# A graph network on one core: the capacity check beside the layers, edge ranges from static neighbourhoods, weights and degrees inside the first strip

## The chip, the core and the metric

The kernel runs on one core of a Trainium2 chip. The metric is device time in microseconds (us), the median of several executions. The kernel before took 2136.1 us (three runs, 2135.03 to 2141.7). The engines: TensorE (PE; its weight loads stand apart as PEld), VectorE (DVE), ScalarE (ACT), GpSimd (POOL) and SyncE (SP), which issues the plain DMAs. Indirect gathers are issued by POOL.

## The reference

6250 nodes with 256 features, and a list of 106,250 directed edges (`src`, `dst`) that is sorted by `dst`. Four layers of one form follow each other:

```python
def _sage_conv(x, src, dst, Wl, bl, Wr, num_nodes):
    msg = x[src]
    agg = jax.ops.segment_sum(msg, dst, num_segments=num_nodes)
    deg = jax.ops.segment_sum(jnp.ones((src.shape[0],), x.dtype), dst, num_segments=num_nodes)
    mean = agg / jnp.maximum(deg, 1.0)[:, None]
    return jnp.einsum('nd,od->no', mean, Wl) + bl + jnp.einsum('nd,od->no', x, Wr)
```

Layer 0 works on relu(norm(x) * gamma + beta), and its result is added to x and normalised. Layers 1 to 3 run on that, with a relu between them; their result is added to it and normalised again.

## The kernel before

Every value is held as two float16 parts (a high part and the rest), scaled by powers of two that are worked out from bounds on weights and features. 6272 padded nodes make NT = 49 tiles of 128.

**Two ways of summing neighbours.** The first 30 tiles (15 strips of 256 nodes) are summed densely: a 0/1 matrix A, 128 x 49 x 256 per strip, is multiplied with all features (`aggregate`, 4 matmuls for each of the 49 feature tiles). A is counted from the edges: 64 groups of 4 nodes per strip; for two groups at a time DVE makes one-hot vectors (`hot`: `f_hot_key`, `f_hot_lo`), PE multiplies them (`count`, into `f_ps_build`), and ACT copies the counts to A (`keep`, `f_a`). In layer 0 strip s+1 is counted while strip s is summed, and A is stored to DRAM; layers 1 to 3 load it, one 3 MB strip at a time. The other 19 tiles are gathered: for each of 327 chunks of 128 edges POOL fetches the source rows (`f_msg`, a ring of 19 buffers), DVE makes a one-hot of the target (`hot_chunk`), PE multiplies (`add_chunk`, `f_ps_gather`).

**The order of the work.** A layer is 15 x 49 = 735 slots. In each slot every engine runs its own list in a fixed order: PE an `aggregate`, a chunk in about every second slot (from slot 28 on), two `count`s or one, and a `project` where a tile's sums are ready; DVE the `hot`s of the slot, the steps of earlier jobs, and `hot_chunk`s. At the start of layers 1 to 3 POOL waits until all features of the layer before are stored.

**Ahead of the first strip** stands a block of its own, `find_windows`. DVE and ACT count, for each of 14 columns of 112 node groups, how many of the 831 rows of 128 edges begin below the group's first node (L491, L435); POOL fetches that row (L420, 14 gathers); DVE counts inside it (L502, L503); POOL fetches 128 edges from there (L426, 14 gathers); DVE cuts them into a key and a low part (L520 to L525), PE and ACT transpose these. Between, DVE works out the weights' bounds (with row sums by PE, L205) and splits all weights in two (L267, L269), and normalises the 49 tiles of x in 7 batches (L281 to L315, with ACT at L290 and L302). At the end DVE counts each node's degree (L530, L531), sums the degrees, and compares the sum with the number of edges: the check that no group has more than 128 edges and no chunk falls outside its window (`dense`).

Then every engine loads `dense` into a register and branches: to the fast path (`Fast`), or to a slow general one. The fast path first sends the degrees through DRAM to turn them (L1400, L1404), scales them (L1320 to L1324), and counts the first strip's A (64 groups) with nothing else beside it; then slot 0 begins.

## Time and profile before

| | |
|---|---|
| profiled execution | 2141.67 us, span 2139.9 us |
| the three runs | 2135.03, 2136.1, 2141.7 us |
| PE busy | 1909.3 us, 89% of the span |
| DVE, ACT, POOL busy | 1104.2 us (52%), 470.3 us (22%), 1314.6 us (61%) |
| first matmul of the first strip | 207.57 us |
| mean granted TensorE clock | 0.952 |

The profiled execution has the time of the slowest of the three runs. A row of the timeline gives the start and the length of an instruction (or of several of one kind that stand together, `x7`), the engine, the line, and what it writes and reads; in brackets how long the engine sat idle before it and what ended that. Rows of the chain of waits give the work that the end was waiting for.

### The profile page before, as it was taken

How to read it: one execution, taken by the hardware profiler on the slowest of the kernel's cores; microseconds unless marked ns; L12 is line 12 of the kernel's file. 1: busy time of each engine (PE TensorE's matmuls, PEld its weight loads, DVE VectorE, ACT ScalarE, POOL GpSimd, SP SyncE). 2: the span in 40 equal slices, each digit the busy share in tenths (PEclk: the TensorE clock that was granted, in tenths of full speed). 3: DMA queues.
4: the chain of work that ended last, by engine and by line, in shares of the span. 5: the costliest groups of instructions: out<-in, count | busy, mean ns of one | idle time of the engine just before them, and what ended most of it. 6: DMA issues, size and time to landing. Idle time of an engine off the chain costs nothing.

```text
span 2139.9 us, 54030 instructions
## 1 busy us (share of the span) xinstructions
PE 1909.3 (89%) x22342; PEld 1703.3 (80%) x22342; DVE 1104.2 (52%) x3869; ACT 470.3 (22%) x966; POOL 1314.6 (61%) x1348
## 2 busy tenths in 40 slices
PE   1004999999999989999999989999999899999998
PEld 1001888888888878999999979999999789999997
DVE  6885777778778533333343323333333234444444
ACT  3223545455545300000000100100011001111111
POOL 3303566666666237777777177777775377777771
PEclk8555999999999999999999999999999999999999
DMA  4524465565656555666666456666666467766771
GB/s 140 172 86 104 168 220 185 186 233 182 236 181 226 211 198 194 240 238 214 208 244 243 159 184 236 240 227 207 229 241 209 175 205 252 248 225 232 261 254 58
DMA packets 144385, 436.09 MB, mean 204 GB/s; under 512 B 36096, under 2 KB 92800, under 8 KB 136208
## 3 DMA queue, kind: packets, MB, share of 16 engines
q1 hardware_dynamic: 80240, 258.68, 32.5%
q0 software_dynamic: 63904, 173.94, 26.5%
q8 instruction: 183, 3.00, 0.6%
q14 instruction: 58, 0.48, 0.1%
HBM read 343.67 MB, written 88.83 MB: 202 GB/s over the span
## 4 chain that ended last, share of the span: by engine, by line
PE 81%; DVE 4%; DMA 3%; POOL 1%; issue 1%; ACT 1%; SPq 0%; DVEq 0%; ACTq 0%
PE f_ps_agg L1059 55%; PE f_ps_proj L1028 12%; PE f_ps_gather L1047 8%; PE f_ps_build L1002 4%; PE f_ps_root L1012 2%; DMA f_msg<-h_dram,chunk_src 1%; POOL f_msg L1179 1%; DMA f_res<-in_x_dram 1%; ACT f_a L1114 1%; DVE f_hot_key L1201 1%; DVE f_hot_lo L1204 1%; DMA h_dram<-hp 0%; DVE f_y L1230 0%; DMA f_deg_n<-f_deg_dram 0%; DVE f_y L1236 0%
## 5 line engine op out<-in xcount | busy, mean ns | idle before, releaser
L1179 POOL DMA_INDIRECT f_msg<-h_dram,chunk_src x1308 | 1277.8, 977 | 725.4 <-issue 342.1
L1059 PE MATMUL f_ps_agg<-f_a,hp 128*128 128x256 f16 x11760 | 1541.1, 273 | 0.6 <-ACT f_a L1114 0.6
L1059 PEld LDWEIGHTS f_ps_agg<-f_a,hp 128*128 128x128 f16 x11760 | 1054.1, 98 | 104.2 <-ACT f_a L1114 1.0
L1212 DVE TENSOR_SCALAR f_hot_dst<-iota,chunk_dst 128x82 f16<-128x82 f16 (+38 forms) x1308 | 325.6, 262 | 341.3 <-PE f_ps_gather L1047 331.5
L1047 PE MATMUL f_ps_gather<-f_hot_dst,f_msg 128*128 128x83 f16 (+40 forms) x6432 | 397.7, 187 | 26.3 <-DMA f_msg<-h_dram,chunk_src 18.9
L1047 PEld LDWEIGHTS f_ps_gather<-f_hot_dst,f_msg 128*128 128x128 f16 x6432 | 356.2, 97 | 57.5 <-issue 33.3
L1114 ACT ACTIVATE f_a<-f_ps_build 128x392 f16<-128x392 f32 x480 | 238.0, 498 | 283.2 <-PE f_ps_build L1002 271.2
L1230 DVE SCALAR_TENSOR_TENSOR f_y<-f_ps_proj,f_c_sum,vec 128x256 f32<-128x256 f32 x196 | 94.5, 482 | 332.9 <-PE f_ps_proj L1028 332.6
L1123 ACT ACTIVATE f_root_t<-f_ps_root 128x512 f16<-128x512 f32 x196 | 116.5, 595 | 565.2 <-PE f_ps_root L1012 561.0
L1002 PE MATMUL f_ps_build<-f_hot_key,f_hot_lo 128*128 128x196 f16 x960 | 202.1, 257 | 34.4 <-DVE f_hot_lo L1204 28.8
L1201 DVE TENSOR_TENSOR f_hot_key<-iota_wide,key_t 128x392 f16<-128x392 f16 x480 | 170.4, 355 | 13.0 <-PE f_ps_build L1002 11.2
L1028 PE MATMUL f_ps_proj<-f_w,f_root_t 128*128 128x256 f16 x1176 | 161.1, 273 | 0.0
L1002 PEld LDWEIGHTS f_ps_build<-f_hot_key,f_hot_lo 128*128 128x128 f16 x960 | 90.8, 99 | 71.2 <-ACT f_a L1114 27.8
L1136 ACT ACTIVATE f_sums_t<-f_ps_agg 128x512 f16<-128x512 f32 x60 | 35.8, 597 | 492.2 <-PE f_ps_agg L1059 492.1
L1204 DVE TENSOR_TENSOR f_hot_lo<-iota_wide,lo_t 128x256 f16<-128x256 f16 x480 | 137.1, 286 | 0.0
L1028 PEld LDWEIGHTS f_ps_proj<-f_w,f_root_t 128*128 128x128 f16 x1176 | 115.4, 98 | 13.6
L1028 PE MATMUL f_ps_proj<-f_w,f_sums_t 128*128 128x256 f16 x720 | 98.9, 274 | 6.0 <-DVE f_y L1236 4.5
L1294 DVE SCALAR_TENSOR_TENSOR f_sums_t<-f_ps_agg,f_sums_t 128x512 f16<-128x512 f32 x60 | 41.4, 690 | 105.9 <-ACT f_sums_t L1136 105.9
L1236 DVE SCALAR_TENSOR_TENSOR f_y<-f_ps_proj,c_root,f_y 128x256 f32<-128x256 f32 x196 | 94.1, 480 | 3.1
L1028 PEld LDWEIGHTS f_ps_proj<-f_w,f_sums_t 128*128 128x128 f16 x720 | 70.4, 98 | 15.1 <-DVE f_y L1236 5.1
L1012 PE MATMUL f_ps_root<-ident,hp 128*128 128x128 f16 x784 | 75.9, 219 | 0.0
L456 PE MATMUL w_ps<-ident,w_lo 112*128 112x112 f32 x9 | 1.9, 400 | 80.3 <-DVE w_lo L521 80.3
(111 smaller groups left out, 768.8 us busy)
## 6 DMA issues: line engine op xcount, KB each, us to landing
f_a<-f_a_dram SPq DMA_DIRECT2D x45, 3136.0 KB
f_a_dram<-f_a SPq DMA_DIRECT2D x15, 3136.0 KB
f_msg<-h_dram,chunk_src POOLq DMA_INDIRECT x1308
h_dram<-hp SPq DMA_DIRECT2D x147, 128.0 KB
hp<-in_x_dram SPq DMA_DIRECT2D x7, 896.0 KB, 5.6
h_dram<-hp SPq DMA_DIRECT2D x7, 896.0 KB
f_res<-in_x_dram SPq DMA_DIRECT2D x49, 128.0 KB
f_x_dram<-f_res SPq DMA_DIRECT2D x49, 128.0 KB
```

The lines of the kernel that those rows point to most:

```text
L1002: nc.tensor.matmul(self.ps_build[:, g // 2 % 2, (g % 2) * KW:(g % 2 + 1) * KW], self.hot_lo[:, n // BATCH % HOTS, :, g % BATCH], self.hot_ ...
L1012: last = nc.tensor.matmul(self.ps_root[:, part, k, :], self.hp[:, job.layer % 2, job.tile, part, k * P:(k + 1) * P], sh.ident16[:], start= ...
L1028: last = nc.tensor.matmul(self.ps_proj[:, side, :], own[:, part, k, :], self.w[:, job.layer % 2, w_part, side, k, :], start=(i == 0 and k ...
L1047: last = nc.tensor.matmul(self.ps_gather[:, (layer * PAIRS + p) % 2, k, a:b], self.msg[:, m % RING, part * D + k * P:part * D + (k + 1) * ...
L1059: last = nc.tensor.matmul(self.ps_agg[:, strip.slot, k, :], self.hp[:, strip.layer % 2, h, part, k * P:(k + 1) * P], self.a_sb[:, strip.sl ...
L1114: nc.scalar.activation(self.a_sb[:, strip.slot, :, 2 * GD * j:2 * GD * (j + 1)], self.ps_build[:, j % 2, 0:2 * KW].rearrange("p (d h) -> p ...
L1123: nc.scalar.activation(self.root_t[:, job.even], self.ps_root[:], ACT.Copy).then_inc(self.root_out, 1)
L1179: pool.indirect_dma_start(out=self.msg[:, m % RING, :], out_offset=None, in_=self.h_dram[layer], in_offset=bass.IndirectOffsetOnAxis(ap=sh ...
L1201: nc.vector.tensor_tensor(self.hot_key[:, slot], sh.iota_wide[:], sh.key_t[:, n:n + BATCH].unsqueeze(1).to_broadcast([P, KW, BATCH]), ALU. ...
L1204: nc.vector.tensor_tensor(self.hot_lo[:, slot], sh.iota_wide[:, 0:P], sh.lo_t[:, n:n + BATCH].unsqueeze(1).to_broadcast([P, P, BATCH]), AL ...
L1212: nc.vector.tensor_scalar(self.hot_dst[:, m % HOT_RING, 0:CHUNK_WIDTH[c]], sh.iota[:, 0:CHUNK_WIDTH[c]], sh.chunk_dst[:, c:c + 1], None, A ...
L1230: nc.vector.scalar_tensor_tensor(out=y, in0=self.ps_proj[:, 0, :], scalar=self.c_sum[:, layer, job.tile:job.tile + 1], in1=vec[:, layer, : ...
```

## The change

- **One block.** The block `find_windows` and the branch before the layers go. What it did is now the beginning of each engine's list in the fast path (`Prep`), and a part of it stands in the 49 slots of the first strip (`late`, `weights_high`, `count_from`, `place_degrees`, `check_totals`). The check's result is computed there too. Each engine loads it (`redo`) and branches after the last layer, to the general path or past it.
- **Edge ranges.** Each group gets, from the host's arrays, 96 values of `dst` at every 16th edge around the place where it would start if edges were spread evenly. One comparison and one sum over these give the start of its 128 edges; the first set of gathers and the counting inside a row go. The groups are now 13 columns of 128; 8 columns are fetched first (strips), 5 later (these serve the degrees alone).
- **Batches of x.** All 7 are loaded without waits into buffers of their own. DVE's loop over them also holds the cutting of the edges and the first strip's one-hots in two halves; the high part is now made by ACT (Relu).
- **First strip.** Its A is counted in the prologue, half at a time. Slots 0 to 48 hold: the weights' scales, the split of the weights (high part by ACT, rest by DVE), the degrees (65 small matmuls at slot 22, 16 at slot 27, DVE at 24 and 29), and the check.
- **Chunks** begin at slot 60 in layer 0 and slot 36 in layers 1 to 3 (28 before) and end where they did; the ring has 17 buffers (19 before), as POOL's first gather waits for the weights' split, which uses the same memory. Projections of gathered tiles are sorted 10 slots earlier among the jobs.

On DVE, the list ahead of slot 0 ended like this before (degrees, check, and the fast path's first rows):

```order
L315 SCALAR_TENSOR_TENSOR hp<-hp 128x7x256
L530 TENSOR_SCALAR w_row_dst<-w_rel 112x1792
L531 TENSOR_REDUCE deg<-w_row_dst 112x14
...
L542 TENSOR_SCALAR w_both<-w_ps 1x2
L543 TENSOR_TENSOR dense<-w_both 1x1
L381 UNCONDITIONAL_BRANCH
L1448 UNCONDITIONAL_BRANCH
L1450 TENSOR_LOAD dense
```

and ends like this now (L1421 compares keys for the degrees, L1397 is the rest of a batch of x, L607 the first one-hot of slot 0, which is for strip 1):

```order
L1397 SCALAR_TENSOR_TENSOR f_hp<-f_hp 128x7x256
L1421 TENSOR_SCALAR f_hp<-key_t 128x1664 x5
L1388 TENSOR_TENSOR f_hp<-f_hp,f_res 128x1792
L1392 TENSOR_TENSOR f_hp<-f_hp,f_res 128x1792
L1397 SCALAR_TENSOR_TENSOR f_hp<-f_hp 128x7x256 x2
L607 TENSOR_TENSOR f_hot_key<-iota_wide,key_t 128x392
```

No count of degrees, no check and no branch stands there any more; the last two batches of x stand directly ahead of slot 0.

On DVE, slots 29 to 33 of the first strip hold, between the one-hots (L607, L610), the degrees (L1512 to L1519), the weights' rests (L1501) and the check's sums (L1522 to L1526):

```order
L1512 COPY f_deg_all<-f_ps_proj 128x4x13
L1514 TENSOR_REDUCE p_total<-f_deg_all 128x1
L1515 TENSOR_REDUCE p_total<-f_deg_all 128x1
L1516 TENSOR_SCALAR f_deg_all<-f_deg_all 128x49
L1517 RECIPROCAL f_deg_all<-f_deg_all 128x49
L1519 TENSOR_SCALAR f_c_sum<-f_deg_all,f_c_root 128x49 x4
L607 TENSOR_TENSOR f_hot_key<-iota_wide,key_t 128x392
L610 TENSOR_TENSOR f_hot_lo<-iota_wide,lo_t 128x256
L1501 SCALAR_TENSOR_TENSOR f_hp<-f_msg,p_w_scale,f_hp 128x1024
L1522 TENSOR_TENSOR f_y<-chunk_dst,f_root_t 128x327
```

Before, only one-hots stood in these slots.

On PE the list ahead of the first strip's matmuls (L674) is now this (L1208 are transposes of the edges, L584 the counts for A, L1226 the weights' row sums):

```order
L1208 MATMUL f_ps_gather<-ident,f_a 128x128 x8
L1208 MATMUL f_ps_root<-ident,f_a 128x128 x4
L1208 MATMUL f_ps_proj<-ident,f_a 128x128 x4
L584 MATMUL f_ps_build<-f_hot_key,f_hot_lo 128x196 x32
L1226 MATMUL f_ps_gather<-f_hp,ones 128x256 x16
L584 MATMUL f_ps_build<-f_hot_key,f_hot_lo 128x196 x32
L1208 MATMUL f_ps_root<-ident,f_a 128x128 x4
L1208 MATMUL f_ps_proj<-ident,f_a 128x128
L674 MATMUL f_ps_agg<-f_a,f_hp 128x256 x4
L584 MATMUL f_ps_build<-f_hot_key,f_hot_lo 128x196
```

Slot 0 is the row L674 with the count of strip 1 (L584) behind it, which needs the first one-hot of DVE's slot 0.

The core of the diff:

```diff
-CHUNKS_FROM, CHUNKS_TO = 28, SLOTS - 22
+CHUNKS_FROM, CHUNKS_TO = [60] + [36] * (LAYERS - 1), SLOTS - 22
...
-RING = 19
+RING = 17
...
+        prep.gpsimd(pool)
+        pool.wait_ge(prep.chunks_in, 64)
+        pool.wait_ge(prep.w_lo, LAYERS)
...
+                if strip.q == 0 and i % PT == 0:
+                    pe.wait_ge(prep.x_pieces, i // PT + 1)
+                if strip.q == 0 and i == DEGREES_AT[0]:
+                    prep.count_from(pe)
+                if strip.q == 0 and i == DEGREES_AT[1]:
+                    prep.place_degrees(pe)
...
+                if strip.q == 0:
+                    prep.late(dve, i)
...
+    def gpsimd(self, pool):
...
+        pool.wait_ge(self.starts_ready, 1)
+        for c in range(WC):
+            part, i = c // WC1, c % WC1
+            pool.indirect_dma_start(
+                out=self.window[part][:, i, :], out_offset=None, in_=self.edges.rearrange("n (t o) -> (n t) o", o=1),
+                in_offset=bass.IndirectOffsetOnAxis(ap=self.start_i[:, c:c + 1].bitcast(U32), axis=0)
+            ).then_inc(self.windows_in[part], 16)
...
+        self.copies = 0
+        act.wait_ge(self.made, 2)
+        for it in range(BATCHES + 1):
+            if it < BATCHES:
+                deviations(it)
+            if it > 0:
+                high(it - 1)
+            if it < BATCHES:
+                norm(it)
+            if it == 2:
+                copy(0, sh.lo_t, 0, 4)
...
+            if it == 3:
+                act.wait_ge(self.weights_in, 16)
+                nc.scalar.activation(self.w_abs, self.w_all, ACT.Abs).then_inc(self.abs_done, 1)
+                for j in range(SG // 4):
+                    fast.keep(act, Strip(0, 0), j)
+            if it == 4:
+                for j in range(SG // 4, SG // 2):
+                    fast.keep(act, Strip(0, 0), j)
+            if it == 6:
+                copy(2, sh.key_t, 8, 4)
+                copy(3, sh.key_t, 12, 1)
...
+        def find_starts():
+            dve.wait_ge(self.heads_in, 32)
+            dve.wait_ge(self.made, 1)
+            link(nc.vector.tensor_tensor(self.below, self.heads_t, wide(self.first_dst[:], WC, NEAR), ALU.is_lt))
+            link(nc.vector.tensor_reduce(self.start_f[:], self.below, AX_X, ALU.add))
...
+        find_starts()
+        first_scale()
+        for it in range(BATCHES + 2):
+            if it < BATCHES:
+                moments(it)
+            if 1 <= it <= BATCHES:
+                scale_and_add(it - 1)
+            if it < BATCHES:
+                factors(it)
+            if it >= 2:
+                low(it - 2)
+            if it == 1:
+                windows(0)
+            if it == 3:
+                dve.wait_ge(self.made, 9)
+                dve.wait_ge(self.copied, 4)
+                for g in range(SG // 2):
+                    fast.hot(dve, Strip(0, 0), g)
+            if it == 4:
+                for g in range(SG // 2, SG):
+                    fast.hot(dve, Strip(0, 0), g)
+            if it == 5:
+                windows(1)
+            if it == 6:
+                compare()
...
+    def late(self, dve, slot):
...
+        if slot in (16, 20, 30, 33):
+            layer = (16, 20, 30, 33).index(slot)
+            dve.wait_ge(self.w_hi, layer + 1)
...
+        if slot == 24:
+            dve.wait_ge(self.counts_done, 1)
...
+        if slot == 29:
+            dve.wait_ge(self.deg_done, 1)
...
+            with pe.If(pe.value_load(sh.redo[:], min_val=0, max_val=1)):
                 other["tensor"](pe)
```

## Rows read from the trace of the kernel before

**Rows 1.** The page, span in 40 slices of 53.5 us, busy tenths.

```profile
PE   1004999999999989999999989999999899999998
PEclk8555999999999999999999999999999999999999
```

**Rows 2.** Timeline, 0 to 110 us: start, length, engine, line, tiles, idle before.

```profile
4.36 0.70 DVE L484 CAST w_heads_f<-w_heads_i 112x831 f32<-112x831 int32 x1 [4.36 <-DMA w_heads_i<-in_heads_dram]
...
18.91 2.89 POOL L420 DMA_INDIRECT w_row_dst<-in_dst_rows_dram,w_row_i  x1 [14.29 <-DVE w_row_i L495]
...
22.10 0.94 POOL L420 DMA_INDIRECT w_row_dst<-in_dst_rows_dram,w_row_i  x1 [0.31 <-issue]
...
65.00 2.02 DVE L502 TENSOR_TENSOR w_rel<-w_row_dst,w_first_dst 112x1792 f32<-112x1792 int32 x1
...
70.39 1.28 DVE L269 SCALAR_TENSOR_TENSOR hp<-hp,p_w_scale 128x1024 f16<-128x1024 f32 x1
...
72.88 1.80 POOL L426 DMA_INDIRECT w_window<-in_edges_dram,w_start_i  x1 [0.30 <-issue]
...
80.33 0.58 DVE L285 BATCH_NORM_AGGREGATE p_mv<-p_stats 128x2 f32<-128x6 f32 x7
...
81.59 2.38 DVE L281 BATCH_NORM_STATS2 p_stats<-hp 128x6 f32<-128x256 f32 x7
81.71 3.55 ACT L302 ACTIVATE hp<-hp,p_shift,p_rstd 128x256 f32<-128x256 f32 x7 [0.47 <-DVE p_shift L295]
...
85.85 1.99 DVE L312 TENSOR_TENSOR hp<-hp,vec 128x1792 f32<-128x1792 f32 x1
...
108.31 1.09 DVE L520 TENSOR_SCALAR w_low_bits<-w_window 112x1792 int32<-112x1792 int32 x1
```

**Rows 3.** Timeline, 170 to 208 us: the check, the branch, A's first strip.

```profile
170.42 0.15 DVE L543 TENSOR_TENSOR dense<-w_both 1x1 int32<-1x1 f32 x1
171.97 0.34 SPq L1347 DMA_DIRECT2D f_w<-w_dram  x1
...
189.40 0.35 DVE L1201 TENSOR_TENSOR f_hot_key<-iota_wide,key_t 128x392 f16<-128x392 f16 x1
...
189.88 0.35 DVE L1201 TENSOR_TENSOR f_hot_key<-iota_wide,key_t 128x392 f16<-128x392 f16 x1
...
190.08 17.43 ACT L1114 ACTIVATE f_a<-f_ps_build 128x392 f16<-128x392 f32 x32 [41.99 <-PE f_ps_build L1002]
...
207.57 1.03 PE L1059 MATMUL f_ps_agg<-f_a,hp 128*128 128x256 f16 x4 [0.59 <-ACT f_a L1114]
```

**Rows 4.** Chain of waits, 171 to 215 us: start, length, what.

```profile
172.35 6.70 DMA f_deg_dram<-deg
...
179.06 7.58 DMA f_deg_n<-f_deg_dram
...
208.77 0.85 PE f_ps_agg L1059 x4
...
214.29 0.44 PE f_ps_agg L1059 x4
```

**Rows 5.** Line L1136, ACT's copy of a strip's sums: shortest/median/longest ns, first and last start.

```profile
L1136 ACT ACTIVATE f_sums_t<-f_ps_agg x60: 597/597/598, 238.9 to 2127.5; 128x512 f16<-128x512 f32 x60
```

**Rows 6.** PE's timeline, waits at the starts of layers 1 and 3.

```profile
777.74 0.24 PE L1047 MATMUL f_ps_gather<-f_hot_dst,f_msg 128*128 128x1 f16 x4 [4.22 <-issue]
...
800.88 0.44 PE L1047 MATMUL f_ps_gather<-f_hot_dst,f_msg 128*128 128x84 f16 x4 [5.37 <-DMA f_msg<-h_dram,chunk_src]
...
1687.69 0.24 PE L1047 MATMUL f_ps_gather<-f_hot_dst,f_msg 128*128 128x1 f16 x4 [1.84 <-issue]
```

**Rows 7.** The page, costliest groups: count, busy us, mean ns, idle before.

```profile
L1179 POOL DMA_INDIRECT f_msg<-h_dram,chunk_src x1308 | 1277.8, 977 | 725.4 <-issue 342.1
...
L1047 PE MATMUL f_ps_gather<-f_hot_dst,f_msg 128*128 128x83 f16 (+40 forms) x6432 | 397.7, 187 | 26.3 <-DMA f_msg<-h_dram,chunk_src 18.9
```

**Rows 8.** DMA issues: count, KB each, median us to landing.

```profile
w_heads_i<-in_heads_dram SPq DMA_DIRECT2D x1, 363.6 KB, 3.5
...
w_window<-in_edges_dram,w_start_i POOLq DMA_INDIRECT x14, 6.5
```

More of the change, by code:

```diff
@@ L30 @@
 SG = SW // GD
-GP = 112
-GC = NG // GP
-GW = -(-NS * SG // GP)
+WC = -(-NG // P)
+WC1 = -(-NS * SG // P)
+STEP = 16
+NEAR = 96
 SPREAD = 4.0
@@ L1073, in body @@
                     turn(JOB_AT[now - TURN_AT])
-                for c in chunks_at(slot):
+                for c in chunks_at(layer, slot):
                     add_chunk(layer, c)
@@ L1090, in body @@
                     for g in groups_at(i):
-                        count(strip.next(), g)
-        for g in range(SG):
-            count(Strip(0, 0), g)
+                        self.count(pe, strip.next(), g)
+        prep.tensor(pe)
         for layer in range(LAYERS):
@@ L1159, in body @@
                         if g % 2:
-                            keep(strip.next(), g // 2)
-        for j in range(SG // 2):
-            keep(Strip(0, 0), j)
+                            self.keep(act, strip.next(), g // 2)
+        prep.scalar(act)
         for layer in range(LAYERS):
@@ L1263, in first_part @@
             def first_part():
+                if layer == 0 and job.tile in range(W_TILES.start, W_TILES.stop):
+                    dve.wait_ge(prep.w_out, 16)
                 if job.norm:
@@ L1419, in build @@
+def build(nc, x, heads, edges, chunks, plan, starts, weights, vectors, out):
     with ExitStack() as ctx:
@@ L1423, in build, with _ @@
         with ExitStack() as part:
[L1424 to L1428 removed]
+            other = general(nc, Mem(nc, part, ctx), sh, x, edges, weights, vectors, out)
+        fast = Fast(nc, mem, sh, x, out)
+        prep = Prep(nc, mem, sh, fast, x, heads, edges, chunks, plan, starts, weights, vectors)
+        with nc.Block() as block:
+            @block.tensor
+            def _(pe):
+                fast.tensor(pe, prep)
+            @block.scalar
+            def _(act):
+                fast.scalar(act, prep)
+            @block.vector
+            def _(dve):
+                fast.vector(dve, prep)
+            @block.gpsimd
+            def _(pool):
+                fast.gpsimd(pool, prep)
+            @block.sync
+            def _(sp):
+                fast.sync(sp, prep)
         block = ctx.enter_context(nc.Block())
@@ L1441, in _ @@
         def _(act):
-            dense = act.value_load(sh.dense[:], min_val=0, max_val=1)
-            with act.If(dense):
-                fast.scalar(act)
-            with act.Else():
+            with act.If(act.value_load(sh.redo[:], min_val=0, max_val=1)):
                 other["scalar"](act)
```

1012 lines of the change are left out of this document (518 added, 494 removed).

## The prediction

> **What bounds the kernel now.** I read the page's slices first. PE does almost nothing in the first four (to 214 us) and is nearly full in the rest, at the full granted clock after a short climb [rows 1]. So the time has four parts: when the first strip starts, what that strip costs more than a full PE would, the waits at the starts of layers 1 to 3, and the end. The first matmul of the first strip stands at 207.57 us [rows 3]; the copy of its sums, which waits for its last matmul, at 238.9 us, and that of the last strip at 2127.5 us [rows 5]. Between those two, 1888.6 us for 59 strips, PE's only notable idle time is 26.3 us ahead of gathered matmuls, 18.9 of it for `f_msg` [rows 7]; the waits stand where a layer begins, 4.22, 5.37 and 1.84 us being the larger shown [rows 6]. POOL is idle 725 us ahead of its gathers [rows 7]: not a bound.
>
> Ahead of 207.57 the timeline shows a relay: heads landed at 4.36 us, the first set of gathers from 18.91, counting at 65.00, weights split at 70.39, the second set of gathers around 72.88, batches of x about 81 on, cutting at 108.31 [rows 2]; then the check (170.42), the branch (first DMA after it 171.97) [rows 3], the degrees' way through DRAM, 6.70 and 7.58 us in the chain of waits [rows 4], and the first A, 17.43 us on ACT for 32 copies [rows 3].
>
> **The change part by part.**
>
> *The prologue.* All its work now hangs on one DVE list, so I add that up, with the waits for others. The heads are 128 x 1248 words, 639 KB, against 363.6 KB in 3.5 us [rows 8]: landed at about 5.4 us (4.4 to 6.9 by scaling the start too). A comparison and a sum over 1248 at 1.13 ns a column (2.02 us for 1792, L502 [rows 2]) are 2 x 1.41, with four small steps of 0.2: starts known at 9.0. POOL: hand-over 0.6, first gather 2.9, seven more at 0.94 + 0.31 = 1.25: the last issued at 21.3; landing 6.5 [rows 8]: 27.8. DVE meanwhile does the bounds of gamma and beta (2.6), batch 0's moments and half of the next round, until about 23.5, then waits 4.3. Cutting 1024 columns: two operations at 1.15 (L502's rate) and three at 0.62 (L520, 1.09 for 1792 [rows 2]) = 4.2: at 32.1 done.
>
> A full round of the batch loop: statistics 2.38 and 0.58, scale and add 2 x 1.99 (L312), the rest of the low part another 2.0 by the same size, some 0.7 of small steps: 9.6 us [rows 2]. The high part left DVE: ACT does norm 3.55 [rows 2] and Relu, 2.1 us at the rate of L1136 (597 ns for 512 [rows 5]). As that rate holds a fixed start, I take four fifths of it for long operations, 1.7. That and the square root make 5.6 in a round: less than 9.6, so hidden. Round 2 ends at 41.7, round 3 at 51.2. Its 16 pairs of one-hots then follow ACT's copies at 17.43/32 = 0.545 us [rows 3], and ACT first has to finish Relu, norm and an Abs of 4096 (3.8; 4.8 by the whole rate): about 57.7. So 64.7, of it 5.9 waiting. Round 4: 74.2; second half, after ACT's norm: 84.1. Round 5 and 640 columns of the other windows: 94.9. Round 6: 104.4; the comparison for the degrees waits for ACT's copies until 108.3 and takes 2.8 (five of 1664 in f16, half of L520's rate; 5.1 at that rate): 111.1. Last scale, add and low: 117.2; the last low part: 119.3; the first one-hot of slot 0: **120 us**. PE's own list is free at about 97, but the count for strip 1 behind the first matmuls needs that one-hot. Lower bound: DVE's busy time alone, 97 us, and 5.4 for the heads, with some waits left: 108. Upper: 130, every wait doubled. Where 207.57 stood, now 120: **-87.6**. This holds the deleted round trip of the degrees (14.3), check and branch (1.4), and the 17.4 of the first A, which now lies beside the batches. If its cover were gone, the 17.4 would come back.
>
> *The first strip.* It took 238.9 - 207.57 = 31.3 us, about five of its 49 groups at the lower of the clock's levels (0.85 against 0.44 us [rows 4]). PE gets 65 matmuls of one column (0.062 us each by the gathers' 397.7/6432 [rows 7]: 4.0) and 16 small ones, 0.9: 27.3 + 2.8 + 4.9 = 35. DVE gets beside its one-hots (32 x 0.48 [rows 3] = 15.2) some 17 us: four rests of weights at 1.28 [rows 2] 5.2, scales 5.5, degrees 2.6, counts and check about 3. Together 33, less than PE's 35, but not evenly: slot 29 waits for the degrees' matmuls and has then 6.9 us in five slots where PE has 2.8, and slot 24 waits for 65 counts. That leaves some 5.5 of stall, and 1.5 around it: **42 us, +10.7** (33 if all is hidden, +2; 46 if slots 1 to 12 stall too, +15).
>
> *Chunks.* Ten that stood in strip 0 move to later strips of layer 0 at about 0.10 us of PE: **+1.0** (0 to 2).
>
> *Starts of layers 1 to 3.* The first chunk comes eight slots later, eight times 0.48 us or 3.9. Layer 1's wait of 4.22 goes almost whole and with it the slower matmuls behind it, 6 together; layer 3's 1.84 goes, with smaller ones behind it: 3. The second wait (5.37) stands 23 us into the layer, where the program has the 3 MB load of the next strip's A in flight, and that load is issued where it was: I take the gather as late behind it, and the wait stays. **-9**, all three layers (0 to -26, the whole idle time).
>
> *The end.* Barrier, load of `redo` and branch stand behind the last store now. The check, load and branch took 170.57 to 171.97, 1.4 us [rows 3]: **+1.5** (0 to +5, as nothing of before shows a branch past a long stretch that is taken, and a page of DMA latency, 6.7 [rows 4], would be far).
>
> At nothing: the ring of 17 (17 x 1.25 = 21 us of gathers in flight against a landing of 6.5; if landings grow past 21, POOL waits), the order of jobs, POOL's wait for the weights' split (over before slot 60), the stores of x.
>
> The Trainium skill ("Runtime: NRT & Kernel Launch", section "Instruction fetch mechanics") says that a taken branch whose target is not among the pages at hand forces a fetch before the engine goes on. By it the end may cost several us over 1.5; no row of before shows a taken branch at the end, the 1.4 us being a branch of the fast path.
>
> **Sum.** -87.6 + 10.7 + 1.0 - 9 + 1.5 = -83.4. The profiled execution took 2141.67, the slowest of the three shown; it would become 2058.3. The median is 2136.1, so I predict 2136.1 - 83.4 = 2052.7, **2053 us**.
>
> **Rivals.**
>
> *A. All waits for gathers vanish.* For: eight slots (3.9 us) are close to the second wait's 5.37. Against: if the load holds that gather back, it does so wherever the first chunk stands. Then -26 in place of -9: 2036.
>
> *B. The windows land behind x and the weights.* Nothing holds back the 8.3 MB of x and weights any more; before, a batch waited for the one two before it. If a gather's packets queue behind them, the windows come at about 49 us, not 27.8, +21: 2074. For: PE waited 5.37 us for a chunk's gather while a load of 3 MB was in flight [rows 6]. Against: the 6.5 of before was measured with two batches in flight.
>
> A gather took 1.80 us right behind the weights' split on DVE, against 0.94 elsewhere [rows 2]; on the eight gathers that would be at most 8 x 0.86 = 7 us, which lies inside the upper bound of 130. The Trainium skill ("SBUF — State Buffer", section "Who interferes with whom") says that some modes of DVE's copies and scalar operations hold the port that GpSimd uses, for writing descriptors too. That one slow gather agrees with it; by the rule the time could be up to 2060.
>
> *C. Strip 0 doesn't hide its new work.* If the 17 us of DVE and the weights' copies on ACT come one after another, the strip takes 55 rather than 42: 2066.
>
> *D. POOL becomes the bound (slower).* Chunks now take slots 36 to 713 for 327, 2.07 slots of 1888.6/59/49 = 0.65 us, 1.35 us each; POOL issues one in 1.25. If landings outgrow the 17 buffers, the pitch becomes landing time over 17: to lose the 83 us on 981 gathers it needs 1.35 + 0.085 = 1.44 us each, a landing of 24 us. From there on the kernel is slower than before: 2137 to 2160, say 2145. For: 17 is less than 19, and POOL's idle time has 342 us of issue. Against: PE waited for `f_msg` only 18.9 us in all, and the median row of landings is 6.5.
>
> **How the numbers follow.** Forecast 0.55 (2040 to 2066), A 0.17, B 0.15, C 0.10, D 0.03. The range for 8 in 10 takes in A's and B's times and the prologue's bounds of -12 and +10 with the strip's -9 and +4: **2033 to 2080**. A measurement of this kernel tells 0.3%, 6.4 us, from no change. Only D is not faster, and it falls mostly beyond that: faster 0.96, same 0.01, slower 0.03.
>
> **What would show it.** The first count of slot 0 at 120 us, after a first matmul near 97; windows landed at 28 and DVE's wait for them about 4 us; waits of DVE's one-hots for PE in rounds 3 and 4, 6 us; the first copy of sums at 162; stalls of PE in slots 24 to 33; at the starts of layers 1 and 3 one wait of about 5 us left each; some 1.5 us between the last store and the end. Wrong would be: DVE idle for `window` until 40 us or more (B), the first strip over 50 us (C), gathers that PE waits for through a whole layer (D), none at all (A).

## The result and the profile after

The changed kernel took 2055.6 us (median of four runs, 2053.59 to 2058.89) against 2136.7 for the kernel before in the same job: a ratio of 0.9618, 95% interval 0.9597 to 0.9639, 81.1 us less. The forecast was 2053 us, 83.4 less. The profiled execution took 2053.59 us with a span of 2051.8, 88.1 less than the profiled one of before; it had the lowest time of its four and the one of before the highest of its own, and that explains the larger difference. The parts below are differences between these two traces.

The page's slices after, PE's busy tenths and its granted clock (51.3 us a slice), against [rows 1]:

```profile
PE   0469999999999799999999899999999999999998
PEclk9789999999999999999999999999999999999999
```

PE is full from the fourth slice (154 us) on instead of the fifth (214). The copy of a strip's sums, which stood at 238.9 and 2127.5 us [rows 5], is now L748, in the view of one line:

```profile
L748 ACT ACTIVATE f_sums_t<-f_ps_agg x60: 597/597/598, 154.6 to 2038.7; 128x512 f16<-128x512 f32 x60
```

The same copies at the ends of layers 0, 1 and 2, from ACT's timeline of before (L1136) and after (L748):

```profile
758.48 0.60 ACT L1136 ACTIVATE f_sums_t<-f_ps_agg 128x512 f16<-128x512 f32 x1 [1.15 <-PE f_ps_agg L1059]
...
1217.32 0.60 ACT L1136 ACTIVATE f_sums_t<-f_ps_agg 128x512 f16<-128x512 f32 x1 [1.15 <-PE f_ps_agg L1059]
...
1670.82 0.60 ACT L1136 ACTIVATE f_sums_t<-f_ps_agg 128x512 f16<-128x512 f32 x1 [1.15 <-PE f_ps_agg L1059]
```

```profile
680.84 0.60 ACT L748 ACTIVATE f_sums_t<-f_ps_agg 128x512 f16<-128x512 f32 x1 [1.15 <-PE f_ps_agg L674]
...
1136.40 0.60 ACT L748 ACTIVATE f_sums_t<-f_ps_agg 128x512 f16<-128x512 f32 x1 [1.15 <-PE f_ps_agg L674]
...
1587.97 0.60 ACT L748 ACTIVATE f_sums_t<-f_ps_agg 128x512 f16<-128x512 f32 x1 [1.15 <-PE f_ps_agg L674]
```

From these and the start of the first strip the five terms of the sum follow:

| part | before, us | after, us | measured | forecast |
|---|---|---|---|---|
| to the first strip's start (after: PE's restart) | 207.57 | 114.96 | -92.6 | -87.6 |
| first strip, to the copy of its sums | 31.3 | 39.6 | +8.3 | +10.7 |
| rest of layer 0 | 519.6 | 526.2 | +6.6 | +1.0 |
| layers 1 to 3, to the last copy | 1369.1 | 1357.9 | -11.2 | -9 |
| last copy to the end of the span | 12.4 | 13.1 | +0.7 | +1.5 |
| sum | | | -88.1 | -83.4 |

The forecast was near because its large term held; the rest of layer 0 is the one that missed. That the sum lies so close is partly luck: the five terms are off by -5.0, -2.4, +5.6, -2.2 and -0.8 us, and the one that came out dearer hides part of the others.

Stretches of one trace can differ by some us from those of another kernel that runs the same program there. Five kernels of the experiments change layers 1 to 3 alone (chunks from 28, 52 and 56, and two edits of a load of A). Their rest of layer 0 takes 526.5 to 530.6 us, and the changed kernel's 526.2 is below all of them; their start lies within 0.5 us of its 114.96, their first strip takes 39.6 to 42.1 us. So the miss in the rest of layer 0 is +6.6 to +11.0 against the one trace of before.

**The prologue.** Timeline, the instructions of DVE, POOL and PE on which the term rests; in brackets how long the engine was idle before one and what ended that:

```profile
8.24 0.17 DVE L1350 CAST p_start_i<-p_start_f 128x13 int32<-128x13 f32 x1
...
8.70 1.11 POOL L1178 DMA_INDIRECT f_a<-in_edges_dram,p_start_i  x1 [6.47 <-DVE p_start_i L1350]
...
24.53 0.69 DVE L1408 TENSOR_SCALAR f_a<-f_a 128x1024 int32<-128x1024 int32 x1 [0.43 <-DMA f_a<-in_edges_dram,p_start_i]
...
36.10 0.17 DVE L1382 SCALAR_TENSOR_TENSOR p_shift<-p_mv,p_rstd 128x7 f32<-128x7 f32 x1
...
54.90 0.36 DVE L607 TENSOR_TENSOR f_hot_key<-iota_wide,key_t 128x392 f16<-128x392 f16 x1 [4.57 <-PE f_ps_build L584]
...
73.20 0.36 DVE L607 TENSOR_TENSOR f_hot_key<-iota_wide,key_t 128x392 f16<-128x392 f16 x1 [0.90 <-PE f_ps_build L584]
...
89.95 1.06 PE L674 MATMUL f_ps_agg<-f_a,f_hp 128*128 128x256 f16 x4
...
99.90 16.18 POOL L1199 TENSOR_SCALAR_AFFINE_SELECT f_hp<-f_hp 128x128 f16<-128x128 f16 x16
...
101.49 4.08 DVE L1421 TENSOR_SCALAR f_hp<-key_t 128x1664 f16<-128x1664 f16 x5 [3.60 <-ACT key_t L1268]
...
113.89 0.52 DVE L607 TENSOR_TENSOR f_hot_key<-iota_wide,key_t 128x392 f16<-128x392 f16 x1
...
114.96 0.32 PE L584 MATMUL f_ps_build<-f_hot_key,f_hot_lo 128*128 128x196 f16 x1 [23.95 <-DVE f_hot_lo L610]
```

PE runs its first four matmuls at 89.95 and then stands for 23.95 us until DVE's first one-hot of slot 0, as foreseen. DVE itself is seldom idle ahead of that one-hot: behind its first instruction 4.57 and 3.60 us are its two longest waits, 0.90 one of the short ones. Its busy time up to there is 96.3 us.

**The first strip.** PE's timeline, 115 to 145 us:

```profile
115.08 1.05 PE L674 MATMUL f_ps_agg<-f_a,f_hp 128*128 128x256 f16 x4
...
119.95 0.60 PE L674 MATMUL f_ps_agg<-f_a,f_hp 128*128 128x256 f16 x4
...
131.96 1.76 PE L1242 MATMUL f_ps_proj<-p_one,f_hp 128*128 128x1 f16 x65
...
137.41 0.26 PE L584 MATMUL f_ps_build<-f_hot_key,f_hot_lo 128*128 128x196 f16 x1 [0.96 <-ACT f_a L595]
...
141.41 0.25 PE L584 MATMUL f_ps_build<-f_hot_key,f_hot_lo 128*128 128x196 f16 x1 [1.15 <-DVE f_hot_lo L610]
...
144.74 0.25 PE L584 MATMUL f_ps_build<-f_hot_key,f_hot_lo 128*128 128x196 f16 x1 [2.13 <-DVE f_hot_lo L610]
```

About five groups run at the lower level of the clock, the one at 89.95 among them (1.05 against 0.60 us for one; granted 0.50 from 115 to 119, and 1.00 from 120 on). The 65 counts take 1.76 us, and the two larger stalls stand where DVE has its rows for the degrees.

**Layer 0's fourth strip.** Timeline of SP, ACT, DVE and PE; the store of A (3 MB) and the residual rows of x:

```profile
222.88 0.32 SPq L936 DMA_DIRECT2D f_a_dram<-f_a  x1
223.24 2.96 SPq L954 DMA_DIRECT2D f_res<-in_x_dram  x3
...
224.11 0.60 ACT L748 ACTIVATE f_sums_t<-f_ps_agg 128x512 f16<-128x512 f32 x1 [1.26 <-PE f_ps_agg L674]
...
236.32 0.42 DVE L841 TENSOR_TENSOR f_y<-f_y,f_res 128x256 f32<-128x256 f32 x1 [4.88 <-DMA f_res<-in_x_dram]
...
237.52 0.25 PE L584 MATMUL f_ps_build<-f_hot_key,f_hot_lo 128*128 128x196 f16 x1 [3.10 <-DVE f_hot_lo L610]
...
268.70 0.60 ACT L748 ACTIVATE f_sums_t<-f_ps_agg 128x512 f16<-128x512 f32 x1 [1.33 <-PE f_ps_agg L674]
```

Three loads of 128 KB are issued right behind the store, and DVE gets the first of them 13 us later, with PE behind DVE. The kernel before had no such wait in this strip.

**Starts of layers 1 to 3.** PE's timeline, the longest wait of each layer and the one ahead of layer 1's first chunk, against [rows 6]; behind it the gathered matmuls in the page's costliest groups, against [rows 7]:

```profile
700.87 0.24 PE L662 MATMUL f_ps_gather<-f_hot_dst,f_msg 128*128 128x1 f16 x4 [1.50 <-issue]
...
718.04 0.39 PE L662 MATMUL f_ps_gather<-f_hot_dst,f_msg 128*128 128x69 f16 x4 [5.98 <-DMA f_msg<-f_h_dram,chunk_src]
...
1171.01 0.41 PE L662 MATMUL f_ps_gather<-f_hot_dst,f_msg 128*128 128x76 f16 x4 [4.43 <-DMA f_msg<-f_h_dram,chunk_src]
...
1621.80 0.44 PE L662 MATMUL f_ps_gather<-f_hot_dst,f_msg 128*128 128x84 f16 x4 [2.76 <-DMA f_msg<-f_h_dram,chunk_src]
```

```profile
L662 PE MATMUL f_ps_gather<-f_hot_dst,f_msg 128*128 128x83 f16 (+40 forms) x6432 | 397.6, 187 | 18.2 <-DMA f_msg<-f_h_dram,chunk_src 16.7
```

The waits ahead of the first chunks shrank, those some 17 us later stayed, and PE's idle time ahead of gathers went from 26.3 to 18.2 us. By ACT's copies the first strips of the three layers together went from 93.6 to 79.0 us and the second from 107.0 to 107.3; the other 39 took 3.1 us more, as chunks moved into them.

### The profile page after: what moved, and what is told of

Read it like the earlier page. It is cut to its first block, busy times and chain, and to the rows that moved or that the text cites. A ratio compares the mean times of both kernels' runs of the same rounds, so it can differ in the third digit from the quotient of the medians.

```text
span 2051.8 us, 54180 instructions
## 1 busy us (share of the span) xinstructions
PE 1908.0 (93%) x22424; PEld 1704.6 (83%) x22424; DVE 1058.7 (52%) x3845; ACT 473.9 (23%) x949; POOL 1311.6 (64%) x1351
## 4 chain that ended last, share of the span: by engine, by line
PE 83%; DVE 8%; DMA 5%; ACT 2%; issue 1%; POOL 1%; SPq 0%; DVEq 0%; ACTq 0%
PE f_ps_agg L674 57%; PE f_ps_proj L643 12%; PE f_ps_gather L662 8%; PE f_ps_build L584 4%; DMA f_res<-in_x_dram 2%; PE f_ps_root L623 2%; DMA f_msg<-f_h_dram,chunk_src 2%; DVE f_hot_key L607 1%; DVE f_hot_lo L610 1%; ACT f_a L595 1%; ACT f_hp L1280 1%; DMA f_res<-f_x_dram 1%; DVE f_hp L1388 1%; DVE f_hp L1392 0%; DVE p_stats L1371 0%
## 5 line engine op out<-in xcount | busy, mean ns | idle before, releaser
L797 POOL DMA_INDIRECT f_msg<-f_h_dram,chunk_src x1308 | 1275.9, 975 | 617.2 <-issue 298.1
L674 PE MATMUL f_ps_agg<-f_a,f_hp 128*128 128x256 f16 x11760 | 1538.1, 273 | 0.0
L674 PEld LDWEIGHTS f_ps_agg<-f_a,f_hp 128*128 128x128 f16 x11760 | 1052.2, 98 | 101.8
L662 PE MATMUL f_ps_gather<-f_hot_dst,f_msg 128*128 128x83 f16 (+40 forms) x6432 | 397.6, 187 | 18.2 <-DMA f_msg<-f_h_dram,chunk_src 16.7
L584 PE MATMUL f_ps_build<-f_hot_key,f_hot_lo 128*128 128x196 f16 x960 | 201.2, 256 | 76.7 <-DVE f_hot_lo L610 61.8
L584 PEld LDWEIGHTS f_ps_build<-f_hot_key,f_hot_lo 128*128 128x128 f16 x960 | 90.5, 99 | 115.6 <-issue 44.2
L607 DVE TENSOR_TENSOR f_hot_key<-iota_wide,key_t 128x392 f16<-128x392 f16 x480 | 169.2, 353 | 9.9 <-PE f_ps_build L584 8.5
L748 ACT ACTIVATE f_sums_t<-f_ps_agg 128x512 f16<-128x512 f32 x60 | 35.8, 597 | 469.6 <-PE f_ps_agg L674 469.6
L610 DVE TENSOR_TENSOR f_hot_lo<-iota_wide,lo_t 128x256 f16<-128x256 f16 x480 | 136.1, 284 | 0.0
L834 DVE SCALAR_TENSOR_TENSOR f_y<-f_ps_proj,f_c_root,f_y 128x256 f32<-128x256 f32 x196 | 93.9, 479 | 2.5
L623 PE MATMUL f_ps_root<-ident,f_hp 128*128 128x128 f16 x784 | 76.2, 220 | 0.0
L739 ACT ACTIVATE f_dev_rstd<-f_mv,eps 128x1 f32<-128x1 f32 x98 | 28.5, 291 | 192.1 <-DVE f_mv L850 168.4
```

What stands on the lines that cost most here:

```text
L584: self.nc.tensor.matmul(self.ps_build[:, g // 2 % 2, (g % 2) * KW:(g % 2 + 1) * KW], self.hot_lo[:, n // BATCH % HOTS, :, g % BATCH], self ...
L607: nc.vector.tensor_tensor(self.hot_key[:, slot], sh.iota_wide[:], sh.key_t[:, n:n + BATCH].unsqueeze(1).to_broadcast([P, KW, BATCH]), ALU. ...
L610: nc.vector.tensor_tensor(self.hot_lo[:, slot], sh.iota_wide[:, 0:P], sh.lo_t[:, n:n + BATCH].unsqueeze(1).to_broadcast([P, P, BATCH]), AL ...
L623: last = nc.tensor.matmul(self.ps_root[:, part, k, :], self.hp[:, job.layer % 2, job.tile, part, k * P:(k + 1) * P], sh.ident16[:], start= ...
L662: last = nc.tensor.matmul(self.ps_gather[:, (layer * PAIRS + p) % 2, k, a:b], self.msg[:, m % RING, part * D + k * P:part * D + (k + 1) * ...
L674: last = nc.tensor.matmul(self.ps_agg[:, strip.slot, k, :], self.hp[:, strip.layer % 2, h, part, k * P:(k + 1) * P], self.a_sb[:, strip.sl ...
```

## The experiments

Each is the changed kernel with one edit, unless said. Medians are set against 2055.6 and carry an uncertainty of about 4 us each; where less decides, the trace does. Times in the traces of two kernels are compared by stretches.

**The residual rows two slots earlier.**

```diff
-            if now + 6 in JOB_AT and JOB_AT[now + 6].norm:
-                load_res(JOB_AT[now + 6])
+            if now + 8 in JOB_AT and JOB_AT[now + 8].norm:
+                load_res(JOB_AT[now + 8])
```

> The residual rows of x (f_res) are loaded 8 slots ahead of their job instead of 6. Theory: the fourth strip of layer 0 is 8.6 us longer than the same strip before (44.6 against 36.0 us) because the job that chunks from slot 60 on have moved to slot 153 has its load issued at slot 147, right behind the 3 MB store of A; two slots earlier it stands ahead of that store. Then DVE's wait of 4.88 us for f_res at 236 us goes, the strip comes down to about 36 to 38 us, and the kernel gains 6 to 9 us: 2047 to 2050. Rival: the transfers are full there wherever the load stands, the load lands late all the same, and the time stays at 2055.

2051.6 us, ratio 0.9606 (0.959 to 0.9622). The view of DVE's waits over layer 0, of the changed kernel, then with the edit (us in total, times, longest):

```profile
DVE f_y L841 <- DMA f_res<-in_x_dram: 15.1, 3, 6.4
```

```profile
DVE f_y L841 <- DMA f_res<-in_x_dram: 10.8, 2, 7.4
```

and ACT's copies at the two ends of the fourth strip, in the timeline with the edit:

```profile
225.03 0.60 ACT L748 ACTIVATE f_sums_t<-f_ps_agg 128x512 f16<-128x512 f32 x1 [1.26 <-PE f_ps_agg L674]
...
265.00 0.60 ACT L748 ACTIVATE f_sums_t<-f_ps_agg 128x512 f16<-128x512 f32 x1 [1.33 <-PE f_ps_agg L674]
```

One of three waits is gone and the strip takes 40.0 us instead of 44.6; in the ten other traces with the load at its old place it takes 43.2 to 45.6. The place of the load decides, not the load on the transfers. But I had taken 8.6 us for the price; it is 4.6, or 3.2 to 5.6 by all these traces. The other 4 are no loss: two jobs moved into this strip from the third, which became 3.9 us shorter than before (35.4 against 39.3). That the kernel gained these us is not shown: layer 0 ends no earlier in this trace (681.24 against 680.84), as its first, ninth and last strips are 1.2, 1.4 and 2.7 us longer, and 4.0 us between the medians is no more than their uncertainty.

**Chunks of layers 1 to 3 from slot 28 again.**

```diff
-CHUNKS_FROM, CHUNKS_TO = [60] + [36] * (LAYERS - 1), SLOTS - 22
+CHUNKS_FROM, CHUNKS_TO = [60] + [28] * (LAYERS - 1), SLOTS - 22
```

> Chunks of layers 1 to 3 begin at slot 28 again (36 in the changed kernel). Theory: the later first chunk is what shortened layers 1 to 3 by 11.1 us together, by shorter waits for the first gathers. Then waits of about 4, 2 and 2 us ahead of the first chunk come back in layers 1, 2 and 3, and the kernel takes 8 to 11 us more, 2063 to 2067, with layer 0 unchanged. Rival: the gain came from the order of the jobs or from the ring; then the time stays at 2055.

2064.5 us, ratio 0.9665 (0.9649 to 0.9681), 8.9 more. PE's timeline, the first chunk of layer 1:

```profile
707.52 0.24 PE L662 MATMUL f_ps_gather<-f_hot_dst,f_msg 128*128 128x1 f16 x4 [5.06 <-issue]
```

The wait ahead of the first chunk is back (1.50 to 5.06). The first strips of the three layers are 5.0, 2.3 and 3.5 us longer than in the changed kernel, 10.8 of the 14.6 that they had lost, and the second strips are as long in sum (107.2). So the later start is what shortened these layers; the other 3.8 us stay without a shown cause.

**The add of beta on POOL.**

```diff
-POOL_ADDS = False
+POOL_ADDS = True
```

> The add of beta (7 x 2.02 us) goes from DVE to POOL. Theory: the start of the first strip hangs on DVE's list; 14 us leave it, so the restart of PE comes at about 102 to 105 us instead of 115 and the kernel gains 8 to 12 us, if POOL's add of 128 x 1792 takes less than a round of about 9 us. Rival A: POOL's add takes longer than that or slows DVE beside it, and the restart comes later than 115, the kernel 5 to 30 us slower. Rival B: the start hangs on something else (transfers, ACT), and the restart stays at 115 within 2 us.

2077.8 us, ratio 0.9728 (0.9712 to 0.9745), 22 more. Timeline of POOL, DVE and PE:

```profile
40.01 3.96 POOL L1191 TENSOR_TENSOR f_hp<-f_hp,f_res 128x1792 f32<-128x1792 f32 x1 [7.30 <-DVE f_hp L1388]
...
40.08 3.91 DVE L1382 SCALAR_TENSOR_TENSOR p_shift<-p_mv,p_rstd 128x7 f32<-128x7 f32 x1
...
129.65 10.71 POOL L1199 TENSOR_SCALAR_AFFINE_SELECT f_hp<-f_hp 128x128 f16<-128x128 f16 x16 [0.15 <-POOL f_hp L1194]
...
132.54 0.32 PE L584 MATMUL f_ps_build<-f_hot_key,f_hot_lo 128*128 128x196 f16 x1 [27.52 <-DVE f_hot_lo L610]
```

Rival A held, in its second half. DVE's next instruction, 0.17 us long in the changed kernel, lasts 3.91 us: until POOL's add is over. What DVE gave away in this batch (2.02 us) it lost there and 1.7 us more; ACT waits for that instruction, and DVE in turn for ACT (6.11 us ahead of 37.91). The Trainium skill ("SBUF — State Buffer", section "Who interferes with whom") says that a DVE instruction with two inputs in SBUF contends with a GpSimd instruction that reads SBUF, and that the second to issue is blocked for the whole of the first; the trace agrees, as `p_mv` and `p_rstd` are two such inputs. PE's restart moved from 115.0 to 132.5 with DVE's list, so this also bears out that the start hangs on that list.

**Without POOL's affine selects.** The check adds up the degrees, so without them this kernel goes on to the general path behind its layers and takes 40,141 us; only its start is read.

```diff
-                nc.gpsimd.affine_select(out=to, in_=to, compare_op=ALU.not_equal, fill=1.0, ...
+                nc.gpsimd.memset(self.place[:, q, j, 0:1], 0.0).then_inc(self.made, 1)
```

> POOL's 16 affine selects (16.2 us, 99.9 to 116.1 us) are left out, so the matrices that place the degrees stay zero and each node's degree counts as one. Theory: POOL's work slows DVE beside it; without it the five comparisons take about 2.8 us instead of 4.08, two low parts 4.05 instead of 4.29, one-hots 0.35 instead of 0.52, and the restart comes 1.5 to 3 us earlier, 2052 to 2054. Rival: these operations are as long without POOL's work, and the restart stays at 115.

Timeline of DVE and PE:

```profile
101.49 2.60 DVE L1420 TENSOR_SCALAR f_hp<-key_t 128x1664 f16<-128x1664 f16 x5 [3.60 <-ACT key_t L1267]
...
112.58 0.32 PE L584 MATMUL f_ps_build<-f_hot_key,f_hot_lo 128*128 128x196 f16 x1 [21.57 <-DVE f_hot_lo L610]
```

The five comparisons start at the same 101.49 and take 2.60 us instead of 4.08; the restart is 2.4 us earlier. POOL's selects cost DVE that much. The selects themselves, in the view of their line of the changed kernel (shortest, median, longest in ns):

```profile
L1199 POOL TENSOR_SCALAR_AFFINE_SELECT f_hp<-f_hp x16: 513/852/2142, 99.9 to 115.6; 128x128 f16<-128x128 f16 x16
```

Five of 0.85 or 0.86 us start beside the five comparisons, four of 2.14 beside DVE's four operations of 2 us behind them.

**The second strip's load of A later in SP's list.**

```diff
-                if i == 0 and layer and strip.s < NS - 1:
+                if i == (20 if strip.s == 1 else 0) and layer and strip.s < NS - 1:
```

> In layers 1 to 3 the 3 MB load of A that stands at the first slot of the second strip is issued 20 slots later; all other loads of A stay. Theory: the second wait of a layer (5.98, 4.43 + 1.12 and 2.76 + 0.83 us) comes from that load, which delays the gathers that were issued just ahead of it; with the load later, when more gathers are in flight, these waits go and the slower matmuls behind them too: 10 to 16 us less, about 2041 to 2045. Rival: POOL issues a gather in 1.25 us and PE uses one in about 1.28, so no lead has been built up 20 slots later, the wait only moves into the second strip or to the next load, and the time stays within 3 us of 2055.

2056.6 us, ratio 0.9625 (0.9608 to 0.9642): no difference, but for neither theory's reason. SP's timeline:

```profile
710.32 0.32 SPq L945 DMA_DIRECT2D f_a<-f_a_dram  x1
```

The strip's first matmul stands at 710.12, 0.20 us ahead of the load; in the changed kernel the two stand at 709.32 and 709.52. SP has no wait between those 20 slots, so it reached the load as early as ever. This run decides nothing.

**The same load held by a wait.**

```diff
                 if i == 0 and layer and strip.s < NS - 1:
+                    if strip.s == 1:
+                        sp.wait_ge(self.chunk_done, layer * CH + 16)
                     load_a(strip.next())
```

> In layers 1 to 3 SP waits ahead of the load of A at the start of the second strip until PE has used 16 gathered chunks (SP has no clock of its own: moving the load by 20 slots in its list had left it at the same time, 0.8 us behind the strip's start). Theory: the second wait of a layer comes from gathers held back by this 3 MB load; held for 16 chunks, it no longer meets the layer's first gathers, PE's waits of 5.98, 4.43 + 1.12 and 2.76 + 0.83 us go and the slower matmuls behind them: 10 to 16 us less, 2040 to 2046. Rival: POOL has built up no lead by then (1.25 us a gather against 1.28 us a chunk), the load delays the gathers issued at its new time just as much, and waits of 3 to 6 us stand 10 us later; the time stays within 4 us of 2055.6, or grows if A comes too late for the next strip.

2059.1 us, ratio 0.9633 (0.9616 to 0.9651). Timeline of SP and PE in layer 1:

```profile
726.46 0.32 SPq L945 DMA_DIRECT2D f_a<-f_a_dram  x1
...
733.53 0.31 PE L662 MATMUL f_ps_gather<-f_hot_dst,f_msg 128*128 128x83 f16 x4 [2.13 <-DMA f_msg<-f_h_dram,chunk_src]
...
736.70 0.39 PE L662 MATMUL f_ps_gather<-f_hot_dst,f_msg 128*128 128x83 f16 x4 [1.99 <-DMA f_msg<-f_h_dram,chunk_src]
```

Now the load is 17 us later (709.52 in the changed kernel), and so are the waits: 5.98 us at 718 became 2.13 and 1.99 at 733 to 737. The load is the cause, as the prediction took it to be. The rival's reason holds too: counted in the trace, 5 gathers are issued and not yet used as the load starts, against 3, 3 and 5 in the three layers of the changed kernel. The loads of the later strips meet 9 or more, and PE does not wait behind them.

**Chunks of layers 1 to 3 from slot 52.** The first edit above with 52 in place of 28.

> Chunks of layers 1 to 3 begin at slot 52 (36 in the changed kernel) and end where they did, so one falls on every 2.02 slots. Theory: the first chunk comes 10 us later while POOL starts when it did, so 8 more gathers are in flight as the second strip's load of A starts, and the second waits go: 10 to 14 us less, but some of it is given back by denser chunks (about 2043 to 2050). Rival: chunks are then used every 1.25 us, as fast as POOL issues them, POOL becomes the bound through the layers and waits for gathers spread over all strips: 2056 to 2075.

2042.7 us, ratio 0.9556 (0.954 to 0.9571), 13 less. The page's costliest groups:

```profile
L662 PE MATMUL f_ps_gather<-f_hot_dst,f_msg 128*128 128x83 f16 (+40 forms) x6432 | 396.6, 187 | 10.2 <-DMA f_msg<-f_h_dram,chunk_src 10.0
```

PE's idle time ahead of gathers falls from 18.2 to 10.2 us, and with it the matmuls at the lower clock that follow each wait: over the first two strips of each layer the granted clock is 1.00, against 0.94 to 0.95 in the changed kernel. As the second strip's load starts, 6, 11 and 11 gathers are ahead of PE instead of 3, 3 and 5; layer 3 has no wait over 0.3 us left; the longest is 2.80 us in layer 1, behind the third strip's load. This lead outweighs the denser chunks.

**From slot 56.**

> Chunks of layers 1 to 3 begin at slot 56, one in every 2.01 slots or 1.23 us at 0.612 us a slot, a little faster than POOL issues them (1.25). Theory: POOL's lead of some 16 gathers at the start covers the 0.02 us by which each chunk falls behind (327 x 0.02 = 6.5 us or 5 gathers in a layer), and the time is that of slot 52, 2040 to 2045. Rival: POOL is the bound now, waits for gathers spread over the last strips of each layer, and the time is 2046 to 2055.

2043.8 us, ratio 0.9555 (0.954 to 0.957); idle ahead of gathers 11.8 us. As with 52: POOL isn't a bound there either, though a chunk is due every 1.23 us.

**A ring of 16.**

```diff
-RING = 17
+RING = 16
```

> The ring has 16 buffers instead of 17. Theory: the ring costs nothing at this length, 16 gathers of 1.25 us being 20 us of transfers in flight against about 10 us that the slowest gathers behind a 3 MB load take: within 2 us of 2055.6. Rival: the ring limits how far POOL runs ahead, so that each 3 MB load costs PE about 1.25 us more: 44 loads, up to 55 us, or at least 5 us that the trace shows as waits for gathers in all strips.

2056.6 us, ratio 0.9622 (0.9607 to 0.9637), idle ahead of gathers 17.6 us: one buffer less costs nothing that can be measured.

**The first A's one-hots over five rounds.** (`FIRST_GROUPS` gives each round's groups; PE and ACT follow it. ACT's Abs moves to round 2.)

```diff
-            if it == 4:
-                for g in range(SG // 2, SG):
-                    fast.hot(dve, Strip(0, 0), g)
+            for g in FIRST_GROUPS.get(it, ()):
+                fast.hot(dve, Strip(0, 0), g)
...
-            if it == 6:
+            if it == 7:
                 compare()
```

> The one-hots of the first A are spread over five rounds of the batch loop (7, 7, 6, 6 and 6 pairs) instead of 16 and 16 in two, ACT takes the weights' magnitudes a round earlier, and the comparison for the degrees stands a round later. Nothing is added or left out. Theory: the start hangs on DVE's list with its waits; the waits in the one-hots (4.57 us and 12 shorter ones) and the one ahead of the comparison (3.60 us) go, 8 to 10 us, so PE's restart comes at about 105 to 107 us instead of 115 and the kernel takes 2046 to 2049. Rival: ACT, busy with norm and Relu in each round, delays its copies so that DVE waits as long in five places, and the restart stays within 3 us of 115.

2050.3 us, ratio 0.9583 (0.9564 to 0.9602). Timeline of PE and ACT:

```profile
107.62 0.32 PE L585 MATMUL f_ps_build<-f_hot_key,f_hot_lo 128*128 128x196 f16 x1 [4.40 <-DVE f_hot_lo L611]
...
148.19 0.60 ACT L749 ACTIVATE f_sums_t<-f_ps_agg 128x512 f16<-128x512 f32 x1 [1.04 <-PE f_ps_agg L675]
```

The same instructions in another order bring PE's restart from 114.96 to 107.62: DVE's waits were on the path. The first strip ends 6.4 us earlier, but layer 0 only 2.0 (678.85 against 680.84): its fourth, ninth and last strips are 1.1, 1.1 and 2.3 us longer. That this gives the gain back is not shown: the five kernels with an unchanged layer 0 have 43.2 to 44.9, 40.9 to 41.2 and 32.2 to 35.3 us there, and this one 45.6, 40.9 and 34.7. In the fourth and the last stand DVE's waits for residual rows. In the ninth PE stands 0.96 us ahead of an aggregate (1.23 in several others) for nothing that the profile shows; the changed kernel's own trace lacks that pause, and its cause stays open.

**DVE's late work spread out.**

```diff
-        if slot in (16, 20, 30, 33):
+        if slot in (16, 20, 37, 42):
...
-        if slot == 31:
+        if slot == 34:
```

> In the first strip the rests of the weights of the last two layers stand at slots 37 and 42 (30 and 33 before), the check's sums at slot 34 (31). Theory: the stalls of PE between slots 29 and 34 (1.15, 2.13, 0.33 us and one of 0.96) come from DVE's steps standing close together; spread out they fall to under 1.5 us, and the strip takes 37 us instead of 39.6. Rival: DVE is behind all through the strip, so the stalls only move to later slots, and the strip stays at 39 to 40 us. Either way the kernel's time moves by under 3 us.

2055.0 us, ratio 0.9615 (0.9599 to 0.9631). The copy of the first strip's sums:

```profile
153.26 0.60 ACT L748 ACTIVATE f_sums_t<-f_ps_agg 128x512 f16<-128x512 f32 x1 [1.04 <-PE f_ps_agg L674]
```

With the restart at 114.99 the strip takes 38.3 us instead of 39.6, between the two expectations, and below the 39.6 to 42.1 of all kernels with the same first strip: the stall of 2.13 us went, that of 1.15 and the ones ahead of slot 24 stayed.

**Five edits joined.** Residual rows 8 slots ahead, chunks from 52, one-hots over five rounds, late work spread, and in the last strip of layer 0 the load of A for layer 1 at the 20th slot. That last edit moves the load behind two loads of residual rows in SP's list, not by 20 slots in time.

> Five edits together: the residual rows loaded 8 slots ahead, chunks of layers 1 to 3 from slot 52, the one-hots of the first A spread over five rounds, the weights' rests and the check's sums later in the first strip, and the 3 MB load of A for layer 1 issued 20 slots later in the last strip of layer 0, so that the residual rows of that strip no longer stand behind it. Theory: they touch different waits, so their gains of 4, 13, 5 and 1 us add up, and the last edit takes the wait for f_res near 666 us (6.36 us, 1.8 us of it reaching PE, with slower matmuls behind it), 3 us more: 2055.6 - 26 = 2030, between 2027 and 2035. Rival: what is gained in one place is given back at the next wait for a transfer, as the interleaved one-hots gave back 4 of their 6.4 us by the end of layer 0; then 2036 to 2042.

2026.4 us (five runs, 2023.47 to 2028.2), ratio 0.9474 (0.9461 to 0.9487): 29 less than the changed kernel, 5.3% less than before. DVE's waits over layer 0, and in the timeline ACT's copy at its end:

```profile
DVE f_y L842 <- DMA f_res<-in_x_dram: 4.0, 1, 4.0
```

```profile
666.50 0.60 ACT L749 ACTIVATE f_sums_t<-f_ps_agg 128x512 f16<-128x512 f32 x1 [1.15 <-PE f_ps_agg L675]
```

DVE's waits for residual rows fall from 15.1 to 4.0 us, and the earlier start is kept: the first strip ends 9.0 us earlier than in the changed kernel (145.60), layer 0 14.3 (666.50). Within the uncertainty the gains add up.

## The prediction, step by step

**The start: right in kind, 5 us too late.** It is DVE's list with its waits, as said; adding to it and reordering it moved the restart by 17.6 and -7.3 us. Starts were known at 8.4 us (9.0 forecast); the last of eight gathers was issued at 18.6 (21.3), 1.8 of these 2.7 us because the first took 1.11 us and not the 2.89 taken from [rows 2]; DVE waited 0.43 us for the windows (4.3), and cutting was done at 29.1 (32.1): 3 of the 5 us. DVE's timeline of before shows what stood beside that gather of 18.91 to 21.80:

```profile
18.52 2.29 DVE L213 TENSOR_SCALAR hp<-hp 128x4096 int32<-128x4096 int32 x1
```

A second operation of this kind (L215) ends at 21.69, and the gather 0.11 us behind it. The gather of 1.80 us at 72.88, which the prediction took for a single slow one, likewise ends 0.11 us behind a `TENSOR_SCALAR`, and there are others. So the 2.89 was most likely time spent beside DVE, and no price of a first gather; no run varied it. Full rounds of the batch loop took about 9.1 (9.6). The waits in the one-hots (4.57 and 0.90 us; 5.9 forecast) and ahead of the comparison (3.60; 3.9) came as forecast. Against that, five comparisons took 4.08 us (2.8): alone they take 2.60, and POOL's selects, which my sum held nowhere, add the rest. Rival B, windows behind x and the weights, did not happen: they landed by 24.5 us, not at 49.

**The first strip: right in kind.** 39.6 us against 42; where the 27.3 and 2.8 us in that sum come from, the prediction does not show. The counts are cheaper (1.76 us for 65, forecast 4.0), the stalls from slot 24 on are 0.96, 1.15, 2.13 and 0.33 us (4.6; 5.5 forecast), some 2.5 stand before them. Rival C needed 55 us.

**The rest of layer 0: wrong, +6.6 against +1.0.** Two things failed. A chunk was priced at 0.10 us; it takes 397.6 us / 1308 = 0.30 us of PE's busy time, so ten moved chunks are 3.0. That figure could have been had from [rows 7]. And "the order of jobs" was put at nothing: the chunks' later start moved the first gathered job to slot 153, its load of residual rows came behind a 3 MB store, and that is 4.6 us in this trace, shown by moving the load. Some 3 us came back at the end of the layer, where DVE's wait for residual rows fell from 8.46 to 6.36 us and PE's behind it from 3.33 to 1.82. That is luck of this trace: the five kernels with the same layer 0 have 6.2 to 7.6 and 1.7 to 3.1 us there. The remaining 2 us fit PE's waits for one-hots from the second strip on, in all 14.8 us instead of 9.5, with 3.1 of them behind the residual rows; no run separates them.

**Layers 1 to 3: right in sum and kind (-11.2 against -9), not by layer.** Layer 1 gained 3.3 us (6 forecast), layer 2 1.9 (none), layer 3 6.0 (3). The second wait stayed and is the load's, as held; rival A, that all waits go, did not happen with slot 36. With 52 the three layers take 1343.6 us, 25.5 less than before and near that rival's 26, though 10.2 us of waits remain. Rival D, POOL as the bound, was not reached even at slot 56, nor with a ring of 16. It was nearer than the prediction's 1.35 us a chunk says: that pitch takes layer 0's longer slots in, and layers 1 to 3 alone give 2.07 x 0.62 = 1.28.

**The end: +0.7 against +1.5.** What the Trainium skill ("Runtime: NRT & Kernel Launch", section "Instruction fetch mechanics") says of taken branches would have let it be more; this trace shows no such stall. In the run with the add on POOL the end took 15.3 us instead of 13.1; whether a fetch behind the branch made that, no run separates.
